# Second attention's projections from 16-bit halves, with the rotated halves of the heads in separate banks

### Which function is being tuned?

```python
def _L1_attn_ref(in_features, W_Q, W_K, W_V, W_O):
...
    def _rope(x, theta):
        S, d_k = (x.shape[1], x.shape[-1])
        k = jnp.arange(d_k // 2, dtype=jnp.float32)
        inv_freq = theta ** (-2.0 * k / d_k)
        ang = jnp.arange(S, dtype=jnp.float32)[:, None] * inv_freq
        cos = jnp.cos(ang)[None, :, None, :]
        sin = jnp.sin(ang)[None, :, None, :]
        x_even = x[..., 0::2]
        x_odd = x[..., 1::2]
        y_even = cos * x_even - sin * x_odd
        y_odd = sin * x_even + cos * x_odd
        y = jnp.stack([y_even, y_odd], axis=-1)
        return y.reshape(x.shape)
...
    scale = 1.0 / np.sqrt(np.float32(d_k))
    q = jnp.einsum('kd,bsd->bsk', W_Q, in_features).reshape(B, S, H, d_k)
    k = jnp.einsum('kd,bsd->bsk', W_K, in_features).reshape(B, S, H, d_k)
    v = jnp.einsum('vd,bsd->bsv', W_V, in_features).reshape(B, S, H, d_k)
    q = _rope(q, THETA)
    k = _rope(k, THETA)
...
    scores = jnp.einsum('bhqd,bhkd->bhqk', q, k) * scale
    causal = jnp.tril(jnp.ones((S, S), dtype=bool))
    scores = jnp.where(causal[None, None], scores, -jnp.inf)
    attn = jax.nn.softmax(scores, axis=-1)
...
def reference(...):
    x = L0_attn_X                                  # 4096 rows of 256
...
    x = x + ga * _L0_attn_ref(h, ...)
    h = _layernorm(x, axis=-1) * (1 + cb) + sb
    x = x + gb * _L0_ffn_ref(h, ...)
...
    h = _layernorm(x, axis=-1) * (1 + ca) + sa
    x = x + ga * _L1_attn_ref(h, L1_attn_W_Q, L1_attn_W_K, L1_attn_W_V, L1_attn_W_O)
    h = _layernorm(x, axis=-1) * (1 + cb) + sb
    x = x + gb * _L1_ffn_ref(h, L1_ffn_gate_w, L1_ffn_w1, L1_ffn_w2)
    return x
```

### Which lines change?

The rows are normalised at 1/8 of their size, split into a 16-bit high part (ScalarE) and a 16-bit remainder (GpSimd, for the first chunk VectorE), and turned by DMA transposes out of SyncE's queue instead of by TensorE. The modulation's scale is multiplied into the weights, which are split into 16-bit halves as well and kept in the last chunk's part of the keys' buffer; its shift goes through the weights once and is added to each product by one more matrix multiply of 16-bit rows. So each product of 32 bits becomes three products of 16 bits, and each output gets a seventh one for the shift. The columns of queries and keys are ordered so that the first halves of all heads come out in one bank and the second halves in the next: cosine and sine are then applied to two banks at once with 128 partitions, and GpSimd crosses the halves over by adding or subtracting the other bank's product. There are two buffers of crossed products. The stores take two banks each, half as many issues as before. The constant rows of the keys are filled chunk by chunk, the last one when the weights in their place are no longer read.

The diff; "..." stands for removed lines, which are those of the function above.

```diff
--- before.py
+++ after.py
@@ -1887,183 +1887,286 @@
     OUTS = 2 * KD
     HP = P // 2
     STORES = 2
+    PIECED = 1
+    SCALE = 8.0
+    SCALES = SCALE * L1_DH ** -0.5, SCALE, SCALE
+    TERMS = (0, 0), (0, 1), (1, 0)
     with ExitStack() as ctx:
         def sb(name, shape, dt=F32):
             return ctx.enter_context(nc.sbuf_tensor(f"a1_{name}", shape, dt))
 
...
+        LAST = slice((CHUNKS - 1) * CHUNK, N)
+        w16 = m.keys[:, 0:6, LAST].rearrange("p (i s) (k d) -> p i s k d", s=2, k=KD)
+        bias16 = sb("bias16", [P, 3, D], F16)
+        even = sb("even", [P, CHUNK], F16)
+        normed = sb("normed", [P, TPC, D])
+        rows16 = sb("rows16", [P, TPC, 2, D], F16)
+        ht = sb("ht", [P, 2, 2, KD, CHUNK], F16)
         table = sb("table", [P, 2, 2, CHUNK])
         straight = sb("straight", [P, OUTS, CHUNK])
-        crossed = sb("crossed", [P, 2, CHUNK])
+        crossed = sb("crossed", [P, 2, KD, CHUNK])
         parts = sb("parts", [P, OUTS, 2, CHUNK], F16)
...
+        w = [crossed[:, 0, 0, :], crossed[:, 0, 1, :], straight[:, 3, :]]
+        w = [of.rearrange("p (k e) -> p k e", k=KD) for of in w]
+        folded = straight[:, 0:3, :].rearrange("p i (k e) -> p i k e", k=KD)
+        bias_high = parts[:, 0, :, :].rearrange("p a t -> p (a t)")[:, 0:3 * D].rearrange("p (i d) -> p i d", d=D)
+        shift_rep = m.modb[:, 0, :].rearrange("p (k t) -> p k t", k=KD)
+        size, minus = m.modb[:, 1, 0:TILES], m.modb[:, 1, TILES:2 * TILES]
+        ones16 = sb("ones16", [SHIFT_ROWS, CHUNK], F16)[:, :]
+        with stage(nc, "a1", "w_in", "modb_in", "table_even", "table_odd", "ones", "ones16", "even", "q_in", "size", "minus", "shift_rep", "folded", "w_high", "w_low", "shift_mm", "bias_high", "bias_low",
+                   "piece", "piece_high", "piece_low", "normed", "row_high", "row_low", "ht", "mm", "v_mm", "rot", "sum", "high", "low", "v", "out_0", "out_1", "ones_in", "keys_in") as (block, s):
+
+
+            table_in, parts_out = (s["table_even"], s["table_odd"]), [s[f"out_{n}"] for n in range(2)]
 
             @block.sync
             def _(sp):
+                credit(sp, s["ht"])
                 for n, name in enumerate(("WQ", "WK", "WV")):
-                    sp.dma_start(w[:, n, :, :], a[name].rearrange("(k p) e -> p k e", p=P)).then_inc(s["w_in"], 16)
+                    sp.dma_start(w[n], a[name].rearrange("(k p) e -> p k e", p=P)).then_inc(s["w_in"], 16)
+
+                def turn(c):
+                    if c:
+                        need(sp, s["ht"], 16 * TPC * c)
+                    if c >= 2:
+                        need(sp, s["v_mm"], 2 * (c - 1))
+                    for j in range(TPC):
+                        if c < PIECED:
+                            sp.wait_ge(s["piece_low"], TPC * c + j + 1)
+                        else:
+                            sp.wait_ge(s["row_low"], c - PIECED + 1)
+                        sp.dma_start_transpose(ht[:, c % 2, :, :, j * P:(j + 1) * P].rearrange("p a k t -> p (a k) t"),
+                                               rows16[:, j, :, :].rearrange("p a d -> p (a d)")).then_inc(s["ht"], 16)
+
+                turn(0)
+                turn(1)
                 sp.dma_start(m.modb[:, 2:6, :], m.next_modb).then_inc(s["modb_in"], 16)
                 sp.wait_ge(s["ones16"], 1)
...
+
+                def key_ones(c):
+                    for half in range(2):
+                        row = half * ROWS + KEY_PARTS * L1_DH
+                        sp.dma_start(m.keys[row:row + SHIFT_ROWS, :, c * CHUNK:(c + 1) * CHUNK],
+                                     ones16.unsqueeze(1).broadcast_to([SHIFT_ROWS, PAIRS, CHUNK])).then_inc(s["ones_in"], 16)
+
+                def store(c):
+                    for g in range(2):
                         for part, made in enumerate((s["high"], s["low"])):
...
+                            need(sp, made, 2 * c + g + 1)
+                            sp.dma_start(m.qk[g, part, :, bass.ts(c, CHUNK)].rearrange("(i p) t -> p i t", i=KD),
+                                         parts[:, g * KD:(g + 1) * KD, part, :]).then_inc(parts_out[g], 16)
 
                 for c in range(CHUNKS):
-                    store(c, c % 2)
+                    store(c)
+                    if c + 2 < CHUNKS:
+                        turn(c + 2)
+                    if c < CHUNKS - 1:
+                        key_ones(c)
                     if 0 < c <= KEY_CHUNKS_EARLY:
-                        for n in range(KD, OUTS):
-                            need(sp, parts_out[n], 16 * STORES * c)
+                        need(sp, parts_out[1], 16 * STORES * c)
                         load_keys(sp, m, c - 1, s["keys_in"])
                     for place in range(2):
                         if c == CHUNK_ORDER[place] + 2:
...
+                            need(sp, parts_out[0], 16 * STORES * (CHUNK_ORDER[place] + 1))
                             load_queries(sp, m, b, place, s["q_in"])
+                need(sp, s["v_mm"], 2 * CHUNKS)
+                key_ones(CHUNKS - 1)
                 sp.wait_ge(s["modb_in"], 16)
                 sp.wait_ge(s["q_in"], 16 * 2 * 2 * KEY_PARTS)
-                sp.wait_ge(s["ones_in"], 32)
+                sp.wait_ge(s["ones_in"], 32 * CHUNKS)
                 sp.wait_ge(s["keys_in"], 16 * 2 * KEY_PARTS * KEY_CHUNKS_EARLY)
 
             @block.gpsimd
             def _(pool):
                 credit(pool, s["sum"])
+                pool.memset(even[:, :], 1.0 / HP).then_inc(s["even"], 1)
                 pool.memset(ones16, 1.0).then_inc(s["ones16"], 1)
+
+                def load(c, u):
+                    if c >= 2:
+                        need(pool, s["rot"], 2 * (c - 1))
+                    pool.dma_start(table[:, u, :, :], a["rope"][:, :, bass.ts(c, CHUNK)]).then_inc(table_in[u], 16)
+
+                def row_low(c):
+                    pool.wait_ge(s["row_high"], c - PIECED + 1)
+                    pool.tensor_tensor(rows16[:, :, 1, :], normed[:, :, :], rows16[:, :, 0, :], ALU.subtract).then_inc(s["row_low"], 1)
+
+                def combine(c):
+                    for g in range(2):
+                        need(pool, s["rot"], 2 * c + g + 1)
+                        first, second = g * KD, g * KD + 1
+                        pool.tensor_tensor(straight[:, first, :], straight[:, first, :], crossed[:, g, 1, :], ALU.subtract)
+                        pool.tensor_tensor(straight[:, second, :], straight[:, second, :], crossed[:, g, 0, :], ALU.add).then_inc(s["sum"], 1)
+
+                load(0, 0)
+                load(1, 1)
                 pool.memset(m.v_flat[:, TILES * V_ROW:], 0.0)
                 pool.memset(m.v17[:, :, :, L1_DH:L1_DH + 1], 1.0).then_inc(s["ones"], 1)
...
+                row_low(1)
+                for c in range(CHUNKS):
+                    combine(c)
+                    if c + 2 < CHUNKS:
+                        load(c + 2, c % 2)
+                        row_low(c + 2)
 
             @block.vector
             def _(dve):
                 credit(dve, s["rot"], s["low"])
...
+                dve.tensor_copy(shift_rep, m.modc[:, 0:KD].unsqueeze(2).broadcast_to([P, KD, P])).then_inc(s["shift_rep"], 1)
+                dve.tensor_scalar(size, m.rstd[:, :], 1 / SCALE, None, ALU.mult).then_inc(s["size"], 1)
+                dve.wait_ge(s["size"], 1)
+                dve.scalar_tensor_tensor(minus, m.mean[:, :], -1.0, size, ALU.mult, ALU.mult).then_inc(s["minus"], 1)
+
+                def fold(i):
+                    dve.wait_ge(s["w_in"], 16 * 3)
+                    for k in range(KD):
+                        n = dve.tensor_scalar(folded[:, i, k, :], w[i][:, k, :], m.modc[:, KD + k:KD + k + 1], None, ALU.mult)
+                    n.then_inc(s["folded"], 1)
+
+                def weight_low(i):
+                    dve.wait_ge(s["w_high"], i + 1)
+                    dve.scalar_tensor_tensor(w16[:, i, 1, :, :], folded[:, i, :, :], SCALES[i], w16[:, i, 0, :, :], ALU.mult, ALU.subtract).then_inc(s["w_low"], 1)
+
+                def piece_low(j):
+                    dve.wait_ge(s["piece_high"], j + 1)
+                    dve.scalar_tensor_tensor(rows16[:, j, 1, :], normed[:, j, :], 1.0, rows16[:, j, 0, :], ALU.mult, ALU.subtract).then_inc(s["piece_low"], 1)
+
+                def bias_low():
+                    dve.wait_ge(s["bias_high"], 4)
+                    for i in range(3):
+                        dve.scalar_tensor_tensor(bias16[HP:P, i, :], m.ps[HP:P, i // 2, (i % 2) * D:(i % 2 + 1) * D], SCALES[i] / SCALE, bias_high[HP:P, i, :],
+                                                 ALU.mult, ALU.subtract).then_inc(s["bias_low"], 1)
+
+                def rotate(c, g):
+                    u = c % 2
+                    dve.wait_ge(table_in[u], 16 * (c // 2 + 1))
+                    need(dve, s["mm"], 2 * c + g + 1)
+                    need(dve, s["low"], 2 * (c - 1) + g + 1)
+                    need(dve, s["sum"], 2 * (c - 1) + g + 1)
```

(163 more changed lines are left out.)

55 lines of the change are left out of this document (removed).

### What does the profiler show before the change?

One profiled execution on the slowest core, in us unless ns is written; L12 is line 12 of the kernel. 1 busy time (PEld: TensorE's weight loads), 2 busy tenths in 40 slices (PEclk: granted clock), 3 DMA queues, 4 the chain that ended last, 5 costly groups with the idle time before them and its releaser, 6 DMA issues. The chain is left out here.

```text
span 4272.5 us, 94807 instructions
## 1 busy us (share of the span) xinstructions
PE 3799.4 (89%) x38248; PEld 2138.6 (50%) x38248; DVE 3377.6 (79%) x5459; ACT 2555.2 (60%) x3426; POOL 1298.5 (30%) x1092
## 2 busy tenths in 40 slices
PE   7999999679988969988986899999999999866996
PEld 4888888535554535554553332232333333434664
DVE  5788888779987569987887999999998978584444
ACT  5566666545553336553343777787888887644553
POOL 2123231277864267864340000000000000033552
PEclk8999999889999989999997999999999999977998
DMA  4011110133332033331072000000000000034664
GB/s 102 13 32 34 37 32 19 46 72 62 66 47 53 15 73 63 62 54 33 15 172 36 9 9 1 9 2 2 9 2 1 9 2 9 4 100 94 122 129 112
DMA packets 378678, 188.50 MB, mean 44 GB/s; under 512 B 291796, under 2 KB 369320, under 8 KB 377768
## 3 DMA queue, kind: packets, MB, share of 16 engines
q1 hardware_dynamic: 355656, 147.00, 16.3%
q0 software_dynamic: 13440, 21.24, 2.8%
q10 hardware_dynamic: 9184, 14.68, 1.3%
HBM read 78.33 MB, written 38.58 MB: 27 GB/s over the span
## 5 line engine op out<-in xcount | busy, mean ns | idle before, releaser
L2380 DVE TENSOR_REDUCE s_tops<-ps 128x2 f32<-128x1024 f32 (+3 forms) x1152 | 1250.8, 1131 | 139.8 <-PE ps L2266 100.9
L2349 ACT ACTIVATE s_weights<-ps 128x1024 f32<-128x1024 f32 (+3 forms) x1152 | 1093.7, 953 | 340.6 <-PE ps L2279 191.1
L2301 PE MATMUL ps<-s_weights,v_flat 128*32 128x256 f32 (+1 forms) x8704 | 690.6, 389 | 7.5 <-ACT s_o_t L2355 6.1
L2260 PE MATMUL ps<-keys,s_q 48*128 48x512 f16 (+3 forms) x2304 | 433.5, 374 | 47.1 <-DVE s_tops L2380 27.1
L2279 PE MATMUL ps<-s_q,keys 50*128 50x512 f16 (+3 forms) x2304 | 433.2, 373 | 45.8 <-DVE s_tops L2380 33.6
L2416 POOL CAST s_shift<-s_minus_top 128x16 f16<-128x16 f32 x32 | 6.3, 198 | 1426.5 <-DVE s_minus_top L2387 1426.5
L653 PE MATMUL ps<-a_qt,a_kt 128*128 128x256 f16 x3072 | 375.3, 273 | 3.9 <-POOL s_ones L608 3.9
L2279 PEld LDWEIGHTS ps<-s_q,keys 50*128 50x128 f16 x2304 | 112.0, 93 | 509.6 <-issue 252.1
L1246 PE MATMUL ps<-attention_w,la_yt 128*128 128x512 f16 x1152 | 292.2, 402 | 37.5 <-DMA la_yt<-la_y_parts 30.1
L653 PEld LDWEIGHTS ps<-a_qt,a_kt 128*128 128x128 f16 x3072 | 300.9, 98 | 40.3 <-POOL s_ones L608 4.1
L1321 ACT ACTIVATE la_weights<-ps 128x1024 f32<-128x1024 f32 x124 | 127.0, 1024 | 302.3 <-PE ps L1236 302.3
(11 more groups left out here) (387 smaller groups left out, 7239.5 us busy)
## 6 DMA issues: line engine op xcount, KB each, us to landing
ex_whole<-in_L_ffn_w_dram ACTq DMA_DIRECT2D x14, 1024.0 KB
qk_parts<-a_parts SPq DMA_DIRECT2D x64, 128.0 KB, 4.0
keys<-qk_parts SPq DMA_DIRECT2D x48, 128.0 KB, 5.3
s_q<-qk_parts SPq DMA_DIRECT2D x48, 128.0 KB, 4.9
x<-in_x_dram SPq DMA_DIRECT2D x8, 512.0 KB, 9.0
attention_w<-attention_split SPq DMA_DIRECT2D x2, 2048.0 KB, 9.1
la_table<-in_rotary_dram SPq DMA_DIRECT2D x64, 64.0 KB, 2.1
a_table<-in_rope_dram POOLq DMA_DIRECT2D x8, 512.0 KB, 5.7
```

The costliest lines, as they stand in the source:

```text
L2260: mm = pe.matmul(m.ps[:, bank, 0:width], b.q[rows(half, KEY_PARTS * L1_DH), place % 2, pair, t * P:(t + 1) * P], m.keys[rows(half, KEY_PAR ...
L2301: mm = pe.matmul(m.ps[h * QUAD:(h + 1) * QUAD, OUT, begin:end], m.v_flat[:, first:first + QUAD], weights[:, a % 2, h, begin:end], start=(k ...
L2349: act.activation(weights[:, a % 2, 2 * pair:2 * pair + 2, skip:CHUNK], m.ps[:, bank:end + 1, skip:CHUNK], ACT.Exp).then_inc(s["exp"], 1)
L2380: dve.tensor_reduce(tops[:, u % 2, :, i % 2, t, c], m.ps[:, bank:end + 1, 0:width], AX.X, ALU.max).then_inc(s["max"], 1)
```

### How long did it take before?

| what | value |
|---|---|
| time, median of 3 runs | 4276.4 us (4274.67 to 4279.17) |
| the profiled execution's own time | 4274.23 us |
| span of the profile | 4272.5 us, 94807 instructions |
| busy: TensorE, VectorE, ScalarE, GpSimd | 3799.4, 3377.6, 2555.2, 1298.5 us |
| mean granted clock of TensorE | 0.949 |
| the stage's first DMA issue, and the first product of the next stage | 2145.91 us, 2258.39 us |
| first and last product of queries and keys start | 2153.5 us, 2243.5 us |

### What was expected?

SyncE's issues were to bind the stage: 26 us to the first full store, 70 plus a few to the last transpose, then 2.5, 6, 7 and 4, about 118 against 112; +6 us gives 4282 us, range 4267 to 4294.

### What happened to the run time?

The edit cost 1.0% of the run time.

| | before | after |
|---|---|---|
| time, median | 4275.5 us | 4315.3 us |
| ratio of after to before | | 1.0103, interval 1.0089 to 1.0117 |
| span of the profiled execution | 4272.5 us | 4312.8 us |
| the changed stage, from its first DMA issue to the next stage's first product | 112.5 us | 154.1 us (2137.58 to 2291.7) |
| in it: up to the first product of queries and keys | 7.6 us | 16.9 us (2154.5) |

The kernel became slower by 1.0%, and the changed stage, longer by 41.6 us, accounts for it. In the two profiled executions the unchanged parts nearly cancel: the stage begins at 2137.58 us instead of 2145.91, and the stage behind it took 5.4 us more (1476.0 after 1470.6). The stage begins between 2135.9 and 2138.5 us in all eight kernels with the change or a part of it, about 8 us earlier than in the kernel before, of which there is one profile.

What follows compares the result with a forecast made beforehand.

Steps and rivals of the forecast that it cites:

- The side: Whole kernel: slower by 6 us; chances faster 0.22, same 0.42, slower 0.36.
- three pieces: Changed stage: 26 us to the first full store, 70 plus a few to the last transpose, then 2.5, 6, 7 and 4.
- The two engines' work: Per chunk of the stage: VectorE falls from 11.72 to 7.3 us, TensorE from 11.20 to some 8 to 9 us.
- SyncE's queue binds: Changed stage: SyncE's issues of transposes, stores, fills and loads set the pace, 12.4 us a chunk, or 16.1 with query loads.
- The opening: Start of the stage: pieces, weights' halves and biases come first, so the first full store comes about 26 us in.
- The clock: TensorE in the stage: idle stretches at a lower clock may add some time; no size given.
- The rival of the forecast: Stage: issues are cheaper or overlap, the period falls to TensorE's 9 us, the stage loses 13 us: 4263 us; faster 0.22.

### Why was the prediction wrong?

The forecast was slower by 6 us, 4282 us, in a range up to 4294; the kernel took 4315.3 us, ratio 1.0103 (1.0089 to 1.0117), 40 us more. The side was right and the size was not.

**Main cause.** The change lets DMA transposes out of SyncE's queue turn the rows, where TensorE had turned them, and TensorE then waits for rows (36.3 us before six of the eight chunks). Letting TensorE turn the rows of those six chunks again, with all else of the change in place, brought the time from 4315.3 to 4270.7 us and the stage from 154.1 to 118.7 us, out of 112.5 before: 35.4 of the 41.6 us lost. That kernel also has ScalarE normalise ahead of rounding; with this order and the DMA transposes kept, ahead of the stores, the stage still took 141.3 us.

**Where the sum went wrong.** The forecast put the stage at 118 us in three pieces. Up to the first full store it had 26 us and 37.5 were measured; from there to the last transpose about 72.5, and 92.3 were measured (2175.1 to 2267.4); from there to the next stage 19.5, and 24.3 were measured, with TensorE's products at a low clock again.

**The two engines' work: right for VectorE, nearly so for TensorE.** VectorE was forecast at 7.3 us for a chunk and was busy 7.34 us in a step of 16. Its remainders were 0.26 us longer in the mean of the stage (1.49 instead of 1.23). TensorE was forecast at 8 to 9 us; at full clock its products take 3.0 us for each pair of banks and 3.2 us for the values, 9.2 us, a little more. GpSimd, forecast near 9 us, was busy 9.67.

**"SyncE's queue binds": the right place, the wrong mechanism. This is the step that failed.** The forecast added up how long SyncE needs to issue everything from the first full store to the last transpose, 70 us, and allowed a few for waiting. On that way the changed kernel issued for about 75 us: transposes 34.1 us (29.3 in the forecast), fills 6.9, loads 22.8, and by estimate 11 us of stores, five times the 2.20 us that four took without a wait. The other 17 us of the 92.3 were waits. And with 24 of the stage's 30 key loads moved behind it a chunk still took 16.1 us, after 17.2, though SyncE had much less to issue. What the sum left out are waits in queues kept in order, which close rings, chains of waits that lead back to their own start:

- the transposes of the next chunk but one stand behind the stores; the last of those needs a remainder that VectorE takes only behind the rotation of the following chunk, whose products need the transposes before. One round is 15.5 us: 4.9 products, 2.4 rotation, 1.2 remainder, 0.5 store, 5.2 transposes, 1.3 landing;
- with the transposes put ahead of the stores a second one came up, of 14.9 us: ScalarE keeps the rounding, which waits for a landed store, ahead of normalising the rows that the transposes need;
- with the normalising put ahead of the rounding as well a third one was left, of 12.75 us, read from the trace and not cut by a run: the rows have one buffer, so they are normalised again only when the transposes of the chunk before have landed.

With the 24 loads moved, a chunk went from 16.1 us to 14.9 with the transposes ahead of the stores and to 13.1 with the normalising ahead as well; the stage from 145.9 to 136.4 and 127.9 us. With all loads in place the same two edits took 154.1 to 146.6 and 141.3 us. So order alone is worth 12.8 us of the stage as it stands, and 18.0 where the loads are out of the way. With all loads and both edits SyncE issued for 70.9 of the 76.7 us of five chunks, so there the forecast's reason, issues that fill the queue, did hold. The other 22.6 us that TensorE's own transposes gave (141.3 to 118.7) were not told apart: the third ring, the transposes' issue time beside the loads, their slower issuing in some places (9.05 us for four right behind twelve loads, 5.1 us otherwise), and GpSimd's remainder of the rows all go with the DMA transposes.

The Trainium skill, page "DMA: Bandwidth & Descriptors", section "Anatomy of one DMA — SWDGE (gpsimd) path", says that DMA engines do not wait on semaphores: the wait happens on the sequencer that issues, before dispatch. The trace agrees: four stores were spread over 5.69 us where the last had to wait for its remainder, 2.20 us where none did, and the transposes behind them came that much later.

**The opening: too short by 11.5 us.** The first full store was forecast 26 us into the stage and was over at 37.5 us. The first product came after 16.9 us instead of 7.6 before: the weights landed at 2145.5, 7 us after their issue, and only then could the shift go through them in 32 bits at the low clock and be split:

```profile
2145.53 3.78 PE L2141 MATMUL ps<-a_crossed,modb 128*128 128x256 f32 x8 [13.61 <-DMA a_straight<-in_WV_dram]
2149.10 1.91 PE L2141 MATMUL ps<-a_straight,modb 128*128 128x256 f32 x4
2154.50 1.03 PE L2151 MATMUL ps<-a_ht,keys 128*128 128x512 f16 x2 [3.48 <-DVE a_bias L2037]
```

This is the part of the loss that stays with the rows turned on TensorE (14.5 us to the first product there). Some 4 us of the 37.5 come from VectorE's order, which is the first ring's: with its remainder taken ahead of the next rotation the first full store was over at 33.7 us. Of these 4 us 1.2 are the remainder itself, which took 2.75 us there and 3.94 us in the changed kernel (see the last section).

**The clock: named, not priced.** The forecast said that idle stretches of TensorE may add some. The granted clock of a step fell from 1.00 to between 0.77 and 0.84, and six products of 512 columns took 2.74 us behind an idle stretch instead of 1.46. The products' 4.9 us in the first ring would be 3.0 at full clock, so a wait of one round lengthens the next by 1.9 us. It is an effect of the waits: with the rows turned on TensorE the clock was at 1.00 again from 2162 to 2232 us, where TensorE was busy for 8.7 to 10 us in 10.

**The rival of the forecast**, a period of TensorE's 9 us and 4263 us in all, was wrong as long as SyncE brought the rows: the shortest that a chunk took with DMA transposes, on average over five, was 13.1 us. Even with the rows turned on TensorE, at about 10 us a chunk, the stage stayed 6.2 us above that of the kernel before, since the long opening stays.

### What carries over to other kernels?

When a transfer is moved into a queue that already stores results, write down for each queue kept in order what its head waits for, and follow the waits once around: the sum of the latencies around a ring is a lower bound on the step that no sum of busy or issue times shows. Here 7.3 us of VectorE, 9.2 us of TensorE and 12.6 us of issues (16.4 with queries) ran at 17.2 us a chunk. Work that the next chunk's input needs (its transposes, its normalising) belongs ahead of work that only has to be finished sometime, and TensorE's own transposes, 1.1 us a chunk, were cheaper here than a TensorE that is spared them and waits. Loads at the end of a stage are not free to move either: 24 of them moved behind the stage made the stage shorter by 8.2 us and the next longer by about 20.

### What did the hardware show unexpectedly?

- A DMA transpose issued in a crowded queue can be slow already at the issue: four took 5.1 to 5.2 us behind waits, but 6.66 us in the kernel after, and 8.38 and 9.26 us in the one with VectorE's remainder taken ahead, right behind twelve loads and four stores. It is no rule: with the transposes ahead of the stores four took 5.18 us right behind twelve loads, and later 7.00. The landing, 2.5 us at the median, went up to 7.1 us in the kernel after and 11.9 us in the one with the remainder ahead.
- VectorE's remainder of 1024 columns took 1.22 us in most cases, but once 3.94 us, while GpSimd worked through three instructions one behind the other:

```profile
2170.73 3.94 DVE L2055 TENSOR_TENSOR a_parts<-a_straight,a_parts 128x1024 f16<-128x1024 f32 x1
```

```profile
2169.00 2.15 POOL L1992 TENSOR_TENSOR a_rows<-a_normed,a_rows 128x1024 f16<-128x1024 f32 x1
2171.09 1.27 POOL L1998 TENSOR_TENSOR a_straight<-a_straight,a_crossed 128x512 f32<-128x512 f32 x1
2172.31 1.26 POOL L1999 TENSOR_TENSOR a_straight<-a_straight,a_crossed 128x512 f32<-128x512 f32 x1
```

  It ended at 2174.67, 1.1 us after the last of the three. Five microseconds earlier the same kind of instruction got in between two of GpSimd's, and the second of those took 2.25 us instead of 1.26:

```profile
2164.82 1.27 POOL L1998 TENSOR_TENSOR a_straight<-a_straight,a_crossed 128x512 f32<-128x512 f32 x1 [0.52 <-DVE a_crossed L2048]
2165.46 1.71 DVE L2055 TENSOR_TENSOR a_parts<-a_straight,a_parts 128x1024 f16<-128x1024 f32 x1 [0.72 <-ACT a_parts L2109]
2166.05 2.25 POOL L1999 TENSOR_TENSOR a_straight<-a_straight,a_crossed 128x512 f32<-128x512 f32 x1
```

  The Trainium skill, page "SBUF — State Buffer", section "SBUF: two separate sides", calls the port pair that the two engines share an exclusive lock, held for a whole instruction, which a VectorE instruction with two inputs in SBUF takes against a GpSimd one that reads SBUF. The trace agrees with the waiting. Between GpSimd's instructions the turn went to VectorE at 2166.1 and did not at 2171.1 and 2172.3; what decides it these runs do not show. No run here changed GpSimd's work for this, so the lock is read and not tested.
- The stage behind, the same instructions in every kernel, took 1464.8 to 1476.0 us in the six kernels that leave the loads where they are. Differences of a few microseconds in this kernel are to be read from the stage, not from the whole time.
